# One pipeline over both quantised attentions, the context prepared in the load, spread keys contiguous by sequence

**Profiler page.** The page is one execution under the profiler, slowest core; times in us unless marked ns, Lnnn a source line. Parts: engine busy times, 40 slices in busy tenths (PEclk is TensorE's granted clock), DMA queues, the critical chain, the costliest instruction groups (busy, mean ns, idle before and its releaser), DMA issues. The chain is left out here.

```text
span 1992.6 us, 76551 instructions
## 1 busy us (share of the span) xinstructions
PE 1818.8 (91%) x30742; PEld 1385.4 (70%) x30742; DVE 1270.3 (64%) x3256; ACT 1238.1 (62%) x2186; POOL 857.1 (43%) x1831
## 2 busy tenths in 40 slices
PE   0899999967999999699979997999999997999997
PEld 0477777753777777466657775788887675888886
DVE  5599999864688886655447775565664001567665
ACT  0498898853687887332347774566665432677776
POOL 1588888724688886311012222222221221234333
PEclk9999999975799998699979998899999997999999
DMA  6000000000000000000000000000000000011111
GB/s 209 10 9 11 9 9 12 6 2 9 9 11 12 11 11 8 1 0 0 1 1 3 3 3 2 12 13 12 10 11 9 1 0 4 12 26 28 23 28 32
DMA packets 81791, 29.03 MB, mean 15 GB/s; under 512 B 64944, under 2 KB 77296, under 8 KB 81328
## 3 DMA queue, kind: packets, MB, share of 16 engines
q1 hardware_dynamic: 79872, 20.60, 4.7%
q10 hardware_dynamic: 1584, 3.71, 0.5%
HBM read 10.42 MB, written 4.19 MB: 7 GB/s over the span
## 5 line engine op out<-in xcount | busy, mean ns | idle before, releaser
L989 POOL TENSOR_TENSOR cross_kbd<-cross_kT,consts 128x308 f32<-128x308 f32 (+1 forms) x192 | 117.6, 615 | 533.0 <-PE cross_T L747 526.7
L742 PE MATMUL cross_T<-cross_qT,cross_kbd 32*103 32x128 f32 (+1 forms) x4096 | 321.4, 285 | 0.3
L735 PE MATMUL cross_S<-cross_kbd,cross_qT 32*128 32x308 f32 (+1 forms) x1536 | 278.6, 439 | 6.3 <-DVE cross_mx L1030 4.9
L742 PEld LDWEIGHTS cross_T<-cross_qT,cross_kbd 32*103 32x103 f32 (+1 forms) x4096 | 237.5, 160 | 1.9 <-ACT cross_mT L873 0.8
L1052 DVE TENSOR_REDUCE cross_mx<-cross_S 128x8 f32<-128x616 f32 (+1 forms) x192 | 132.8, 691 | 138.3 <-PE cross_S L735 138.3
L735 PEld LDWEIGHTS cross_S<-cross_kbd,cross_qT 32*128 32x128 f32 x1536 | 119.4, 188 | 117.6 <-issue 112.0
L1030 DVE TENSOR_REDUCE cross_mx<-cross_S 128x8 f32<-128x616 f32 (+1 forms) x192 | 132.3, 689 | 87.8 <-PE cross_S L735 84.8
L779 PE MATMUL cross_O<-cross_E,cross_vz 103*32 103x128 f32 (+1 forms) x5120 | 183.8, 280 | 2.6 <-DVE cross_o L1066 2.6
L1208 PE MATMUL L_ff_H<-L_ff_hT,L_ff_w 128*128 128x512 f32 x384 | 173.6, 602 | 0.0
L860 ACT ACTIVATE cross_E<-cross_T 103x768 f32<-103x768 f32 (+1 forms) x192 | 141.3, 736 | 41.5 <-PE cross_T L747 37.1
L368 ACT ACTIVATE self_E<-self_T,qc 128x1024 f32<-128x1024 f32 x128 | 135.6, 1110 | 38.5 <-PE self_T L220 38.5
(11 more groups left out here) (237 smaller groups left out, 4698.2 us busy)
## 6 DMA issues: line engine op xcount, KB each, us to landing
out<-cross_z SPq DMA_DIRECT2D x15, 256.0 KB, 2.4
cross_vz<-cross_vf SPq DMA_DIRECT2D x64, 38.5 KB
self_kbd<-self_kT SPq DMA_DIRECT2D x64, 32.0 KB, 1.8
cross_kbd<-cross_kT SPq DMA_DIRECT2D x64, 19.2 KB, 1.8
mats<-in_mats ACTq DMA_DIRECT2D x1, 1216.0 KB, 8.7
cross_vz<-cross_vf SPq DMA_DIRECT2D x32, 26.0 KB
cross_vz<-cross_vf SPq DMA_DIRECT2D x32, 25.5 KB
L_ff_w<-in_L_ff_w ACTq DMA_DIRECT2D x3, 256.0 KB, 15.5
```

Source lines behind the costliest of these rows:

```text
L735: last = nc.tensor.matmul(S[:, g, 0:COLS], q_of(b, j), k_of(b, j), start=True, stop=True)
L742: nc.tensor.matmul(ST[u][0:RT, g, t * N:(t + 1) * N], k_of(b, j)[:, c0:c0 + RT], q_of(b, j), start=(t == 0), stop=False, skip_group_check= ...
```

**Timings so far.**

- time, median of 3: 1987.95 us (1978.24 to 1992.52)
- profiled execution: time, span: 1994.59 us, 1992.6 us
- TensorE matmul busy: 1818.8 us, 91% of the span
- VectorE, ScalarE, GpSimd busy: 1270.3, 1238.1, 857.1 us
- mean granted TensorE clock: 0.935
- from 430 to 440 us: TensorE busy 6.61 us, VectorE 9.26 us, clock 0.79
- statistics of the context (L1442): 39 of 294 ns each, on VectorE

**Computes.**

```python
def _fq(x, delta, zp, n_bits):
    xi = _round_ste(x / delta) + zp
    xq = jnp.clip(xi, 0.0, 2.0 ** n_bits - 1.0)
    return (xq - zp) * delta

def _attn(x, ctx, wq, wk, wv, wo, bo, dq, dk, dv, dw):
    ...
    sim = jnp.einsum('bhid,bhjd->bhij', _fq(q, dq, 128.0, 8), _fq(k, dk, 128.0, 8)) * SCALE
    attn = jax.nn.softmax(sim, axis=-1)
    out = jnp.einsum('bhij,bhjd->bhid', _fq(attn, dw, 0.0, 8), _fq(v, dv, 128.0, 8))
    out = out.transpose(0, 2, 1, 3).reshape(b, n, D)
    return out @ wo + bo

h1 = _ln(x, ln1_g, ln1_b)
x = _attn(h1, h1, a1_wq, a1_wk, a1_wv, a1_wo, a1_bo, d_q1, d_k1, d_v1, d_w1) + x
h2 = _ln(x, ln2_g, ln2_b)
x = _attn(h2, context, a2_wq, a2_wk, a2_wv, a2_wo, a2_bo, d_q2, d_k2, d_v2, d_w2) + x
...
```

**Change tried.**

- `quant_attentions` takes both attentions as stages of one pipeline of 128 items. Items 0 to 63 are the self attention, 64 to 127 the one over the context; buffers and semaphores are shared, and what differs is looked up by item. Value tiles and selectors exist once for each stage.
- The norm of the second stage is found inside the pipeline, in two chains of 32 sequences, at steps 40 and 72 (Ln and Exp on ScalarE in place of Sqrt and a reciprocal).
- `prepare_context` is gone. `load` now brings the context in after the first quarter of `x`, finds its statistics, transposes it to `ctxT`, normalises it on ScalarE and GpSimd and transposes it to `chT`; `x`'s deviations are found there too. The loops over statistics are unrolled.
- `kbd` keeps each sequence's keys together, so that scores and turned scores of the second stage read contiguous columns. The rounding no longer interleaves, and the spreading transfers copy four runs of 77 keys.
- GpSimd clears the three slots of `kbd` again at the seam; other clearing moves from the start of the stage into its first steps.

```diff
-    T0, T1 = -11, B + 6
+    NI, NGRP = 2 * B, B // 2
+    T0, T1 = -11, NI + 6
+    CHAINS = ((40, 0, 32), (72, 32, 64))
...
         def k_rows(b, j):
-            rows = kbd[KR * j:KR * j + KR, b // 4 % SLOTS, :, :]
-            if own:
-                return rows.rearrange("p i (s m) -> p i s m", s=4)[:, :, b % 4, :]
-            return rows.rearrange("p i (m s) -> p i m s", s=4)[:, :, :, b % 4]
+            cols = of(b).COLS
+            return kbd[KR * j:KR * j + KR, b // 4 % SLOTS, (b % 4) * cols:(b % 4 + 1) * cols]
 
         def k_chunk(b, j, ch):
-            rows = kbd[KR * j:KR * j + KR, b // 4 % SLOTS, :, :]
-            if own:
-                return rows[:, ch, (b % 4) * M:(b % 4 + 1) * M]
-            at = 4 * chunks[ch] + b % 4
-            return rows.rearrange("p i x -> p (i x)")[:, at:at + 4 * (RT - 1) + 1:4]
+            c = of(b)
+            return k_rows(b, j)[:, c.chunks[ch]:c.chunks[ch] + c.RT]
...
-                    sp.dma_start(kbd[i:125 + i:4, s, i, :], kT[i:125 + i:4, g % 2, :]).then_inc(*s_kbd[s].up(16))
+                    spread = kbd[i:125 + i:4, s, 0:4 * c.COLS].rearrange("p (r x) -> p r x", r=4)
+                    sp.dma_start(spread[:, :, i * c.M:(i + 1) * c.M],
+                                 kT[i:125 + i:4, g % 2, 0:4 * c.M].rearrange("p (r m) -> p r m", r=4)
+                                 ).then_inc(*s_kbd[s].up(16))
...
+                if (g := group_at(t, -7)) is not None and g + SLOTS >= NGRP // 2 and g < NGRP // 2:
+                    pool.wait_ge(*s_R2.at(8 * (g + 1)))
+                    nc.gpsimd.memset(kbd[:, g % SLOTS, 0:4 * stages[1].COLS], 0.0).then_inc(*s_zero.up())
...
+                for i, (at, first, end) in enumerate(CHAINS):
+                    if t == at:
+                        dve.wait_ge(*s_st.at(s_st.total - s_st.base))
+                        variances(first, end)
+                    if t == at + 2:
+                        dve.wait_ge(*s_rs.at(i + 1))
+                        dve.wait_ge(*s_xn.at(end))
+                        shifts(first, end)
...
             for n in range(XC):
-                h = q // 2
-                for m in range(2):
-                    o = n * q + m * h
-                    sp.dma_start(X[:, o * D:(o + h) * D].rearrange("p (b d) -> p b d", d=D),
-                                 x[o:o + h, :, :].rearrange("b t d -> t b d")).then_inc(s_x[n], 16)
-            sp.dma_start(cN[:, 0:CT - 1, :], cflat[0:(CT - 1) * 128, :].rearrange("(t p) d -> p t d", p=128))\
-                .then_inc(T['context_in'], 16)
-            sp.dma_start(cN[0:CREST, CT - 1, :], cflat[(CT - 1) * 128:FLAT, :]).then_inc(T['context_in'], 16)
+                sp.dma_start(X[:, n * q * D:(n + 1) * q * D].rearrange("p (b d) -> p b d", d=D),
+                             x[n * q:(n + 1) * q, :, :].rearrange("b t d -> t b d")).then_inc(s_x[n], 16)
+                if n == 0:
+                    sp.dma_start(cN[:, 0:CT - 1, :], cflat[0:(CT - 1) * 128, :].rearrange("(t p) d -> p t d", p=128))\
+                        .then_inc(s_ctx, 16)
+                    sp.dma_start(cN[0:CREST, CT - 1, :], cflat[(CT - 1) * 128:FLAT, :]).then_inc(s_ctx, 16)
...
+            dve.wait_ge(s_ctx, 32)
+            dve.wait_ge(s_np, 1)
+            for t in range(CT):
+                last = nc.vector.bn_stats(cst[:, t * 6:(t + 1) * 6], cN[:, t, :])
+            last.then_inc(s_st, 1)
+            variances(cst[:, :], cme[:, :], cvar[:, 0:CT], cvar[:, CT:2 * CT], 2)
...
+            dve.wait_ge(s_later, 16 * len(LATER))
```

More of the change, by code:

```diff
@@ L112, in quant_attention @@
         qT = sb("qT", [128, SLOTS, 4, N], BF16)
-        kT = sb("kT", [128, 2, 4 * M], BF16)
-        kbd = sb("kbd", [128, SLOTS, HPG, 4 * M], BF16)
+        kT = sb("kT", [128, 2, 4 * N], BF16)
+        kbd = sb("kbd", [128, SLOTS, 4 * HPG * N], BF16)
         vn = sb("vn", [128, SLOTS, 4, D], BF16)
-        vz = sb("vz", [128, SLOTS, 4, VW], BF16)
+        vz = [sb(f"vz{i}", [128, SLOTS, 4, c.VW], BF16) for i, c in enumerate(stages)]
         mx = sb("mx", [128, 6, NG, HPG])
@@ L130, in quant_attention @@
         oT = sb("oT", [128, 2, N])
-        sel1 = sb("sel1", [128, NCH, RT], BF16)
-        sel2 = sb("sel2", [128, NCH, RT], BF16)
+        sel1 = [sb(f"sel1_{i}", [128, c.NCH, c.RT], BF16) for i, c in enumerate(stages)]
+        sel2 = [sb(f"sel2_{i}", [128, c.NCH, c.RT], BF16) for i, c in enumerate(stages)]
         S = ps("S", [128, 2, BANK])
@@ L156, in inside, with stage, of, of_group @@
         def inside(b):
-            return 0 <= b < B
+            return 0 <= b < NI
+        def stage(b):
+            return b // B
+        def of(b):
+            return stages[b // B]
+        def of_group(g):
+            return stages[4 * g // B]
         def mixed(n):
-            return 0 <= n < B + 3
+            return 0 <= n < NI + 3
         def group_at(t, first):
             g = (t + first) // 4
-            return g if (t + first) % 4 == 0 and 0 <= g < B // 4 else None
+            return g if (t + first) % 4 == 0 and 0 <= g < NGRP else None
         def x_group(t):
@@ L179, in rounded_slot, with rows_of, chain_before, v_spread @@
             return ((t + 6) // 4 + (t + 6) % 4) % 2
+        def rows_of(b):
+            return X[:, (b % B) * D:(b % B + 1) * D]
+        def chain_before(b):
+            return 0 if b < B else 1 + sum(b - B >= first for t, first, end in CHAINS[1:])
+        def v_spread(g):
+            s = g % SLOTS
+            own = sum(of_group(h).own and h % SLOTS == s for h in range(g + 1))
+            if of_group(g).own:
+                return s_vz[s].at(own)
+            return s_vzc[s].at(96 * sum(not of_group(h).own and h % SLOTS == s for h in range(g + 1)))
+        def unit(buf, b, u):
+            c = of(b)
+            return buf[0:c.RT, u, 0:2 * c.NCH * N]
+        def keys(buf, b, j, ch):
+            c = of(b)
+            return buf[0:c.RT, j // 2, ((j % 2) * c.NCH + ch) * N:((j % 2) * c.NCH + ch + 1) * N]
         def q_of(b, j):
@@ L396, in _ @@
                     nc.scalar.activation(dT[:, :], d_out, ACT.Copy).then_inc(*s_dT.up())
+                for i, (at, first, end) in enumerate(CHAINS):
+                    if t == at + 1:
+                        act.wait_ge(*s_var.at(i + 1))
+                        nc.scalar.activation(var[:, B + first:B + end], var[:, B + first:B + end],
+                                             ACT.Ln).then_inc(*s_lnv.up())
+                        act.wait_ge(*s_lnv.at(i + 1))
+                        act.wait_ge(*s_xn.at(end))
+                        nc.scalar.activation(rstd[:, first:end], var[:, B + first:B + end], ACT.Exp,
+                                             scale=-0.5).then_inc(*s_rs.up())
         @block.sync
@@ L410, in _ @@
+                if not c.own:
+                    sp.wait_ge(*s_vclear.at(3))
                     sp.wait_ge(*s_clip.at(3 * g + 3))
[L411 removed]
+                    for i, rows, at, to in ((0, (0, 77), 0, 0), (1, (0, 26), 77, 0), (1, (26, 77), 0, 1),
                                             (2, (0, 52), 51, 1), (2, (52, 77), 1, 2), (3, (0, 77), 26, 2)):
[L413 to L415 removed]
+                        n = rows[1] - rows[0]
+                        sp.dma_start(vz[1][at:at + n, s, :, to * D + 32 * i:to * D + 32 * i + 32],
+                                     vn[rows[0]:rows[1], s, :, 32 * i:32 * i + 32]).then_inc(*s_vzc[s].up(16))
@@ L528, in _, with shifts @@
-            last.then_inc(*s_clear.up())
-            dve.wait_ge(*s_clear.at(2))
-            for t in range(T0, T1):
+                nc.vector.tensor_scalar(unit(pr[:, b % 2, :, :], b, u), unit(p, b, u), 255.0, HALF_ONE, ALU.min,
+                                        ALU.add).then_inc(*s_pr.up())
+            def shifts(first, end):
+                nc.vector.scalar_tensor_tensor(shift[:, first:end], mean[:, first:end], -1.0, rstd[:, first:end],
+                                               ALU.mult, ALU.mult).then_inc(*s_shift.up())
@@ new lines, in variances @@
+            def variances(first, end):
+                st = stats[:, :].rearrange("p (b six) -> p b six", six=6)[:, first:end, :]
+                me, m2e, mo, m2o = (st[:, :, i:i + 1].rearrange("p b o -> p (b o)") for i in (1, 2, 4, 5))
+                m, d, v = mean[:, first:end], var[:, first:end], var[:, B + first:B + end]
+                nc.vector.tensor_tensor(m, me, mo, ALU.add).then_inc(*s_st.up())
+                nc.vector.tensor_tensor(d, me, mo, ALU.subtract).then_inc(*s_st.up())
+                nc.vector.tensor_tensor(v, m2e, m2o, ALU.add).then_inc(*s_st.up())
+                dve.wait_ge(*s_st.at(s_st.total - s_st.base))
+                nc.vector.tensor_scalar(m, m, 0.5, None, ALU.mult).then_inc(*s_st.up())
+                nc.vector.scalar_tensor_tensor(d, d, 0.25, d, ALU.mult, ALU.mult).then_inc(*s_st.up())
+                nc.vector.tensor_scalar(v, v, 1.0 / D, EPS, ALU.mult, ALU.add).then_inc(*s_st.up())
```

(125 more changed lines are left out.)

304 lines of the change are left out of this document (127 added, 177 removed).

**Predicted.** TensorE was taken to bound the kernel where the change acts, busy for all of 600 to 700 us. Gap 66, clock 15 and rate 29 less load 10 gave 100 us off 1988, so 1888 us, range 1862 to 1918.

**Outcome.** The edit saved 3.3% of the run time.

| | before | after |
|---|---|---|
| time, median | 1990.24 us (4 runs) | 1916.95 us (4 runs, 1912.37 to 1939.62) |
| ratio of the runs | | 0.9667, 95% interval 0.9599 to 0.9735 |
| profiled execution, span | 1992.6 us | 1910.6 us |
| TensorE, VectorE, ScalarE, GpSimd busy | 1818.8, 1270.3, 1238.1, 857.1 us | 1763.4, 1239.6, 1244.9, 869.0 us |
| mean granted clock | 0.935 | 0.952 |

The kernel is faster by 3.3%, which is 66 us by the ratio (0.0333 x 1988, so 1922 us from the 1988 that the forecast started from) and 73 us by the medians; 100 us had been forecast. The two profiled executions differ by 82 us, and all of that arises ahead of the feed-forward (84.5 us); what follows takes 1165.8 us before and 1168.3 after.

A forecast was written before the change was run, and what follows sets the result against it.

The forecast's parts named there:

- the gap: Between the attentions' scores: 74 us, where one pipeline needs about 5 and perhaps 3 more; gives back 66 us.
- the rate of the second attention: Second attention: contiguous keys save TensorE 0.5 and 0.3 us an item; 4.3 us expected, 0.45 less, 29 us over 64 items.
- the clock: After the gap, at 0.50 through 480 to 500 us; a pipeline that never drains skips this, worth about 15 us.
- the load: Ahead of the first item: context statistics, transposes and normalisation, partly hidden behind transfers, add 10 us.
- The way to end slower: Load delays start 30 us; seam waits and 0.50 clock stretch second attention over 80 us; about 2000 us; chance of slower 0.01.

**Why the prediction was wrong.**

The forecast was 1888 us, 100 us less than before. Measured were 1916.95 us, 29 us above it and one microsecond under the top of the stated range; by the ratio of 0.9667 (0.9599 to 0.9735) to the kernel before it is 1922 us, above the range. The gain is 66 us by the ratio and 73 by the medians. The direction was right and so was the gap; the rate of the second attention and the clock brought far less than forecast.

**The main cause of the gain.** It is the seam: the pipeline no longer empties between the attentions, and the context is no longer prepared there. Before, the last scores of the first attention started at 396.9 us and the first of the second at 470.7 us; after, they start at 402.1 and 404.0 us. By ratios to the kernel before, the order of the steps being layout, preparation, merging: contiguous keys alone 0.989 (22 us), with the context also prepared in the load, and all else of the change but the merging, 0.9765 (25 us more, where the preparation had stood in the gap from 429.2 to 452.3 us), merged as well 0.9667 (20 us more). The intervals of these ratios are 7 to 14 us wide to either side, so the split among the three steps is rough. In the other order, merging and preparation with the keys still interleaved give 0.9713, 57 of the 66 us.

**The gap and the load: better than forecast.** 66 us for the gap less 10 us for a longer load, 56 us in all, were forecast. The first scores of the second attention came at 404.0 us in place of 470.7: 67 us. The load was the term that was too large: it cost only 1.8 us (first scores at 64.2 in place of 62.4 us), as much of the context's statistics and transpositions ran beside the transfers of `x`.

From there on it missed. From its first scores to the feed-forward behind, the second attention took 356.1 us before and 338.3 after, 17.8 us less, where 29 us for the rate and 15 for the clock had been forecast. With the 67 that makes the 84.5 us by which the profiled executions differ at the feed-forward.

**The rate of the second attention: the step that failed.** It was to fall from 4.76 to 4.3 us an item, 29 us over 64 items. It fell from 4.78 to 4.60, 11 us. Two things lie behind this.

- The forecast left TensorE 3.9 us an item and put 0.4 us of waits on top. It got the 3.9 by taking the busy times of TensorE's groups as parts that add up. They overlap: from 600 to 700 us after the change the thirteen groups sum to 139 us, where TensorE was busy for 94.0. The groups got 0.47 us (turned scores) and 0.25 us (scores) an item shorter, close to the 0.5 and 0.3 forecast, but TensorE's own time only went from 4.78 to 94.0 / (100 / 4.60) = 4.32 us. The floor was 4.3 us and not 3.9. The Trainium skill's page "TensorE: Matmul & The Clock Gate", section "Back-to-back issue gap", says that the spacing of a stream of load and matmul pairs is set by both, pipelined. The trace agrees: turned scores whose records last 228 ns each take 54 ns of group time each, and with only their weights strided, so that a load lasts 181 ns in place of 121, they take 73 ns.
- On top of that floor stand 0.28 us an item in which TensorE waits: of 6 us idle in 100, 3.2 lie ahead of the scores (on VectorE's maximum) and 2.7 ahead of the transposition of the maxima (on GpSimd's parts). With the bias addition on GpSimd cut to 8 of 128 channels, some 0.3 us less work an item, the weight loads' waits on GpSimd's parts fell from 11.8 to 0.7 us in 200 and the rate went to 4.43 us, 0.17 less. So GpSimd, busy 84% and not the busiest engine (ScalarE had 85.5%), set more than half of what stood above the floor; the rest is left to the maximum's waits, which no run took away.

What the layout brings to the rate came from one of its two reads. From 600 to 700 us, with only the turned scores' weights strided, the rate was 4.78 us an item, with only the scores strided 4.62, with neither 4.56.

**The clock: 15 us forecast, about 7 left for it.** Of the 17.8 us the rate takes 11, and the rest is all that the clock and the two ends of the stage can have brought. The level at 480 to 500 us did go from 0.50 to 1.00, as forecast. But refilling at the low clock had cost little: from its first scores to its first scaled item the second attention took 37.1 us before (470.7 to 507.8), all at 0.50, and 39 us after at 1.00 (404.0 to 443.0), with the last items of the first attention, scaled until 438.2 us, now beside it. The forecast counted part of that stretch as lost to the clock, but the merged pipeline took as long over it. Further, behind the first transpositions of the context, now in the load, the clock is at 0.50 from 40 to 80 us, where the kernel before had 1.00. And the end of the stage gained, which was not forecast: with interleaved keys the lower level was granted from about 780 us with items running to 810 us, with contiguous keys only at the last few items. How many microseconds this end is worth was not measured by itself; it is one of the candidates for why contiguous keys alone gave 22 us while their rate explains 8, and differences between executions are the other.

**From trace to median.** The profiled executions differ by 82 us, the medians by 73 and the ratio says 66. One kernel's executions spread with their granted clock: ten of the kernel with contiguous keys alone took 1957.95 us (0.954) to 1985.22 us (0.936). The kernel before was profiled in an execution slower than its median, the changed one in its fastest. How this splits between executions was not tried.

**The way to end slower** that was named, a longer load and a low clock throughout the second attention, did not happen: the load cost 1.8 us and the clock stayed at 1.00 from 400 to 700 us in the profiled execution.

**What to carry to other kernels.**

When a full engine is relieved, do not take the sum of its groups' savings off its time, as its groups overlap: here 0.72 us of group time an item gave 0.46 us. Look next at the engine that stands in its dependency chain, even at 84% busy. Join pipelines whose seam drains TensorE: merging (20 us) was worth about as much as moving the work that stood there (25 us). Of two strided reads on TensorE mend the weights first: they cost about 0.2 us an item, the strided scores 0.06 or less.

**What the runs showed of the hardware.**

- A bf16 matmul that streams 308 columns with a step of four elements took 426 ns, contiguous 299 ns, in the same place of the same kernel. As weights, 103 columns with that step took 181 ns to load in place of 121 (rows below), and their matmuls 271 ns in place of 228. The Trainium skill's page "SBUF — State Buffer", section "Door 1: The DMA port swizzle", has 16-byte lines that run at full rate with two or more hits each; a step of four bf16 elements still hits each line twice, so by that rule it would be free. The runs differ from it, and they decide.

The weight loads of the turned scores from 600 to 700 us, with the weights strided, and then in the changed kernel:

```profile
L251 PEld LDWEIGHTS quant_T<-quant_qT,quant_kbd 32*103 32x103 bf16 x498 | 27.8, 181 | 4.6
```

```profile
L245 PEld LDWEIGHTS quant_T<-quant_qT,quant_kbd 32*103 32x103 bf16 x528 | 18.8, 121 | 4.3 <-ACT quant_E L410 2.2
```

- At the end of the second attention the clock fell to 0.50 earlier in the three profiles with strided weights: at about 780 us with the last item at 810.2 (the kernel before), 699 with 747.8 (merged, all keys interleaved), 718 with 749.1 (merged, the weights alone strided), so 31 to 49 us ahead of the last item. In the five profiles with contiguous weights it fell within 9 us of the last item. What TensorE did just before differs: with strided weights it was busy for 1.5 us or more of the 2 us up to the fall, and with contiguous weights a stretch of 2 us in which it was busy for only 0.5 to 1.0 us came with the fall or up to 4 us ahead of it. First the kernel before, then the changed one, each at its fall:

```profile
778.00:780.00 2.00, 1.54 (x32) 1.25 (x34) 1.74 (x4) 1.64 (x4) 1.53 (x5) 0.75 0.00 0
```

```profile
716.00:718.00 2.00, 0.67 (x3) 0.57 (x3) 1.11 (x3) 1.06 (x2) 1.69 (x5) 0.78 0.00 0
```

- Falls in the middle of the stage were seen in both kernels with one read strided (0.72 from 460 to 480 us with the weights, 0.50 from 570 to 580 us with the scores), so the link is shown for the end of the stage alone, in one profile of each kernel. Once the clock was down, TensorE showed busy without a gap, as its matmuls took longer: in the kernel before a window of 10 us at 0.50 holds 184 of them where 214 stood at 0.95. What in the strided loads leads to the earlier fall stays open.
